# Graph attention, one batch per core: units in periods of four, an ending by query tile, and another lead-in

### What does this kernel compute?

```python
def _layernorm(x, axis=-1, eps=1e-05): ...
def _L0_gnn_ref(input_graph, adj, Wq, bq, Wk, bk, Wv, bv, beta):
    B, N, D, H = (8, 1024, 384, 12)   # as the inputs have them; HD = 32
    q = _split_heads(input_graph @ Wq + bq)
    k = _split_heads(input_graph @ Wk + bk)
    v = _split_heads(input_graph @ Wv + bv)
    scores = jnp.einsum('bhqd,bhkd->bhqk', q, k) / jnp.sqrt(HD)
    adj_e = adj[:, None, :, :]
    scores = scores + beta * adj_e
    scores = jnp.where(adj_e > 0, scores, -9000000000000000.0)
    probs = jax.nn.softmax(scores, axis=-1)
    out = jnp.einsum('bhqk,bhkd->bhqd', probs, v)
    return out.transpose(0, 2, 1, 3).reshape(...)
h = jnp.maximum(_layernorm(x, axis=-1), 0.0)
x = x + _L0_gnn_ref(h, adj, Wq, bq, Wk, bk, Wv, bv, beta)
```

### What was edited?

The 96 units are worked in 24 rounds of four, and each engine's program is written per round. A group's product with V, four visits of two key tiles before, is now two visits of four key tiles, one in each round. The order of the transposes is such that halves of different units follow each other. The three late blocks of Q are made whole, one in each of the first three rounds, and their low parts are made by VectorE; ScalarE's second copy and GpSimd's subtraction go. The last group runs its four heads of one query tile, then of the other, and its product, output, division, addition and store are made for each tile by itself, in PSUM banks of the scores.

In the lead-in the first key block is made in two column halves (two tiles of h each), the first half's high parts ahead of the turning of tiles 2 and 3; the term with the weight's low part comes last. The second Q block is ahead of the first block of the second half of the columns. VectorE, not GpSimd, makes the low parts of the first two thirds of Wk.

```diff
-INVERT_AT, WEIGH_AT, MOVE_AT, TURN_AT, DIVIDE_AT = 3, 2, 10, 12, 13
-STEPS = UNITS + DIVIDE_AT
-
+LAST_UNITS = UNITS - GROUP_UNITS
+
+ROUND = 4
+ROUNDS = UNITS // ROUND
+WEIGH_FROM = 3
...
-BLOCK_ORDER = ((K0, 0), (Q0, 0), (K0, 1), (K1, 0), (Q0, 1), (K1, 1), (K0, 2), (K1, 2), (Q0, 2),
+BLOCK_ORDER = ((K0, 0), (Q0, 0), (K0, 1), (Q0, 1), (K1, 0), (K1, 1), (K0, 2), (K1, 2), (Q0, 2),
                (Q1, 0), (Q1, 1), (Q1, 2))
 FIRST_OF_HALF1 = BLOCK_ORDER.index((K1, 0))
-TURN_DURING = BLOCK_ORDER.index((K0, 1))
+TURN_DURING = BLOCK_ORDER.index((Q0, 1))
+LOW_LAST = (0, 2, 1)
+FIRST_TILES = 2
...
-    return PAIR * pair + r % PAIR, r // PAIR, r % PAIR
-
-
-def due(step, after):
-
-    n, r = divmod(step - after + 1, GROUP_UNITS)
-    return n - 1 if r == 0 and 1 <= n <= GROUPS else None
+    h, s = divmod(r, PAIR)
+    if u >= LAST_UNITS:
+        s, j = divmod(u - LAST_UNITS, GH)
+        h = H - GH + j
+    return PAIR * pair + s, h, s
...
+def visit(q):
+
+    w = q - WEIGH_FROM
+    return divmod(w, 2) if 0 <= w < 2 * (GROUPS - 1) else None
+
+
+def finished(q):
+
+    n, half = divmod(q - WEIGH_FROM, 2)
+    return n if half == 1 and 0 <= n < GROUPS - 1 else None
...
-                    sp.wait_ge(last_res_done, 1)
-                    sp.dma_start(rows(out, pair)[:, :, D - P:D], x_res[:, :, D - P:D]).then_inc(out_st, DMA)
+                    for s in range(PAIR):
+                        sp.wait_ge(last_res_done, s + 1)
+                        sp.dma_start(rows(out, pair)[:, s, D - P:D], x_res[:, s, D - P:D]).then_inc(out_st, DMA)
...
-            for c in range(KC):
-                if c == 1:
-                    invert_std(2)
-                pool.wait_ge(wk_hi, piece(c) + 1)
-                cols = slice(P * c, P * (c + 1))
-                nc.gpsimd.tensor_tensor(wk[:, 1, :, cols].bitcast(f32r), w_raw[0][:, :, cols], wk[:, 0, :, cols],
-                                        ALU.subtract).then_inc(wk_lo, 1)
+            invert_std(2)
+
+            pool.wait_ge(wk_hi, len(W_PIECES))
+            pool.wait_ge(xn_done, NT)
+            cols = slice(P * (KC - 1), P * KC)
+            nc.gpsimd.tensor_tensor(wk[:, 1, :, cols].bitcast(f32r), w_raw[0][:, :, cols], wk[:, 0, :, cols],
+                                    ALU.subtract).then_inc(wk_last_lo, 1)
...
+            for q in range(ROUNDS):
+                u = ROUND * q
+                exponentials(u)
+                n = finished(q)
                 if n is not None:
                     move_o(n)
-                if 0 <= step - 2 < UNITS and moves_half1(step - 2) == "act":
-                    move_pt(step - 2, 1)
-                if 0 <= step - 1 < UNITS and moves_half0(step - 1) == "act":
-                    move_pt(step - 1, 0)
-                if step < LATE_V:
-                    copy_v(NT - LATE_V + step)
-                m = late_block(step)
-                if m is not None:
-                    stage_high(m)
-                    stage_full(m)
+                if q == 0:
+                    copy_v(NT - LATE_V)
+                exponentials(u + 1)
+                if q == 0:
+                    copy_v(NT - 1)
+                if q < WEIGH_FROM:
+                    stage_high(EARLY_BLOCKS + q)
+                move(u - 2)
+                move(u - 1)
+                move(u)
+                exponentials(u + 2)
+                move(u + 1)
+                exponentials(u + 3)
+            move(UNITS - 2)
+            move_o(GROUPS - 2)
+            move_last_o(0)
+            move(UNITS - 1)
+            move_last_o(1)
...
+            split_wk(0)
+            split_h(2)
+            split_h(3)
+
+            dve.wait_ge(b_mm, 1)
+            nc.vector.tensor_copy(b_k[:], ps_s[:, 3, 0:KC]).then_inc(b_moved, 1)
+            nc.vector.tensor_scalar(nbq[:], ps_s[:, 3, KC:2 * KC], -SCALE, None, ALU.mult).then_inc(b_moved, 1)
             statistics(4)
             statistics(5)
-            split_h(2)
-            split_h(3)
+            split_wq(0)
             statistics(6)
             statistics(7)
             moments(2)
-            split_wq(0)
-
-            dve.wait_ge(b_mm, 1)
-            nc.vector.tensor_copy(b_k[:], ps_s[:, 3, 0:KC]).then_inc(b_moved, 1)
-            nc.vector.tensor_scalar(nbq[:], ps_s[:, 3, KC:2 * KC], -SCALE, None, ALU.mult).then_inc(b_moved, 1)
+            split_wk(1)
             for t in range(TPH, NT):
                 normalise(t)
+            split_wq(1)
             stage_low(0)
-            split_wq(1)
-            stage_low(1)
             for t in range(TPH, NT):
                 split_h(t)
+            stage_low(1)
             stage_low(2)
+            stage_low(3)
+            split_wq(2)
+            stage_low(4)
             dve.wait_ge(wv_hi, 1)
             nc.vector.tensor_tensor(wv[:, 1].bitcast(f32r), w_raw[2][:], wv[:, 0], ALU.subtract).then_inc(wv_lo, 1)
-            stage_low(3)
             dve.wait_ge(beta_ld, DMA)
             nc.vector.tensor_scalar(nbeta[:], nbeta[:], -1.0, None, ALU.mult).then_inc(c_neg, 1)
             dve.wait_ge(c_neg, 1)
-            for m in range(4, EARLY_BLOCKS):
+            for m in range(5, EARLY_BLOCKS):
+                if m - 5 < DVE_MASKS:
+                    make_mask(m - 5)
                 stage_low(m)
...
+            for q in range(ROUNDS):
+                u = ROUND * q
+                masked_max(u)
+                masked_max(u + 1)
+                move(u - 2)
+                move(u - 1)
+                masked_max(u + 2)
+                move(u)
+                if q < WEIGH_FROM:
+                    stage_low(EARLY_BLOCKS + q)
+                masked_max(u + 3)
+                move(u + 1)
+                n = finished(q)
                 if n is not None:
                     invert_sums(n)
-                n = due(step, DIVIDE_AT)
-                if n is not None:
                     divide(n)
-                    if n == GROUPS - 1:
-                        add_x(n)
+            move(UNITS - 2)
+            invert_sums(GROUPS - 2)
+            invert_last_sums(0)
+            move(UNITS - 1)
+            invert_last_sums(1)
+            divide(GROUPS - 2)
+            for s in range(PAIR):
+                divide_last(s)
+                add_last_x(s)
...
+            def project_first(n, tiles):
+
+                a, b = TERMS[n]
+                pe.wait_ge(wk_lo if a else wk_hi, 1)
+                pe.wait_ge(h_lo if b else h_hi, tiles.stop)
+                for i in range(KC):
+                    last = nc.tensor.matmul(ps_s[:, 0, P * tiles.start:P * tiles.stop], wk[:, a, i, 0:P].bitcast(f32r),
+                                            hT0[:, b, i, tiles.start:tiles.stop].bitcast(f32r),
+                                            start=(n == i == 0), stop=(n == LOW_LAST[-1] and i == KC - 1))
+                if n == LOW_LAST[-1] and tiles.stop == TPH:
                     last.then_inc(kq_mm, 1)
...
+            def weigh_last_values(s):
+                pe.wait_ge(max_done, UNITS - 1)
+                for k in range(NT):
+                    if k % TPH == 0:
+                        pe.wait_ge(pt_moved[k // TPH], LAST_UNITS + GH * (s + 1))
+                    for j in range(GH):
+                        h = H - GH + j
+                        last = nc.tensor.matmul(ps_s[HD * j:HD * (j + 1), s, 0:P], v[:, k, HD * h:HD * (h + 1)],
+                                                pT[turned_to(LAST_UNITS + j)[0]][:, k, s], start=(k == 0), stop=(k == NT - 1))
+                last.then_inc(last_pv_done, 1)
+
+            def turn_last_output(s):
+                pe.wait_ge(last_o_moved, s + 1)
+                pe.wait_ge(max_done, UNITS)
+                nc.tensor.transpose(ps_s[:, 2 + s, 0:P], oT[(GROUPS - 1) % 2][:, s], ident[:]).then_inc(last_ot_done, 1)
...
             warm(WARM_UP)
-            for t in range(TPH):
+            for t in range(FIRST_TILES):
                 turn_h(t)
                 warm(WARM_AFTER[t])
-            for m in range(EARLY_BLOCKS):
-                for n in range(len(TERMS)):
+            for n in LOW_LAST[:-1]:
+                project_first(n, slice(0, FIRST_TILES))
+            for t in range(FIRST_TILES, TPH):
+                turn_h(t)
+            turn_biases()
+            project_first(LOW_LAST[-1], slice(0, FIRST_TILES))
+            for n in LOW_LAST:
+                project_first(n, slice(FIRST_TILES, TPH))
+            for m in range(1, EARLY_BLOCKS):
+                for i, n in enumerate(order_of_terms(m)):
                     project_kq(m, n)
-                    if m == 0 and n == len(TERMS) - 1:
-                        turn_biases()
-                    if m == TURN_DURING and n < 2:
-
-                        for t in (TPH + 2 * n, TPH + 2 * n + 1):
+                    if m == TURN_DURING and i < 2:
+
+                        for t in (TPH + 2 * i, TPH + 2 * i + 1):
                             turn_h(t)
             for t in range(NT - LATE_V - 1):
                 project_v(t)
```

(149 more changed lines are left out.)

108 lines of the change are left out of this document (60 added, 48 removed).

### Where does the old version spend its time?

The page is one execution under the profiler, slowest core; times in us unless marked ns, Lnnn a source line. Parts: engine busy times, 40 slices in busy tenths (PEclk is TensorE's granted clock), DMA queues, the critical chain, the costliest instruction groups (busy, mean ns, idle before and its releaser), DMA issues.

```text
span 245.8 us, 5351 instructions; the slowest of 8 cores (244.7 to 245.8 us)
## 1 busy us (share of the span) xinstructions
PE 236.3 (96%) x1991; PEld 179.9 (73%) x1991; DVE 208.0 (85%) x373; ACT 185.3 (75%) x331; POOL 89.7 (37%) x77
## 2 busy tenths in 40 slices
PE   7599999999999999999999999999999999999993
PEld 7477889987867676776767677677777767777751
DVE  2989773688879999999999999999999999999931
ACT  2436330489979888988889888898988989898840
POOL 2255999312279018868100395931010010100100
PEclk9979999999999999999999999999999999999998
DMA  5987799984200200110456702003000000030001
GB/s 143 280 296 155 201 231 213 233 205 109 79 0 0 89 0 3 19 70 0 152 128 148 170 12 85 3 0 112 19 1 4 0 3 0 33 98 3 0 4 64
DMA packets 11462, 20.67 MB, mean 84 GB/s; under 512 B 1958, under 2 KB 7340, under 8 KB 11436
## 3 DMA queue, kind: packets, MB, share of 16 engines
q1 hardware_dynamic: 9804, 15.61, 24.5%
q0 software_dynamic: 1632, 4.72, 6.9%
HBM read 9.31 MB, written 1.57 MB: 44 GB/s over the span
## 4 chain that ended last, share of the span: by engine, by line
PE 86%; DVE 6%; ACT 2%; issue 2%; DMA 1%; POOL 0%; SPq 0%; DVEq 0%; ACTq 0%
PE ps_t L789 35%; PE ps_o L808 19%; PE ps_s L767 18%; PE ps_s L730 6%; PE ps_o L747 3%; PE ps_t L747 3%; DVE xb L543 2%; DMA xb<-in_x 1%; PE ps_t L817 1%; DVE hT L549 1%; PE ps_o L730 1%; ACT prob L486 1%; DVE prob L633 1%; DVE stats L529 1%; ACT pT L497 1%
## 5 line engine op out<-in xcount | busy, mean ns | idle before, releaser
L486 ACT ACTIVATE prob<-prob,nmax 128x1024 f32<-128x1024 f32 x96 | 110.7, 1153 | 30.0 <-DVE nmax L633 29.1
L633 DVE CUSTOM_DVE_ANT_0 prob<-ps_s,mask 128x1024 f32<-128x1024 f32 x96 | 116.0, 1210 | 0.0
L789 PEld LDWEIGHTS ps_t<-ident,prob 128*128 128x128 f32 x768 | 89.0, 140 | 32.7 <-issue 19.3
L789 PE MATMUL ps_t<-ident,prob 128*128 128x128 f32 x768 | 111.0, 275 | 0.8 <-ACT pT L497 0.8
L646 DVE COPY pT<-ps_t 128x512 f32<-128x512 f32 x96 | 66.2, 689 | 15.4 <-PE ps_t L789 14.8
L767 PE MATMUL ps_s<-ks,qs 96*128 96x512 f32 x192 | 67.4, 432 | 0.0
L497 ACT COPY pT<-ps_t 128x512 f32<-128x512 f32 x96 | 54.6, 570 | 0.8 <-PE ps_t L789 0.8
L808 PE MATMUL ps_o<-pT,v 128*32 128x256 f32 x768 | 51.0, 385 | 0.6 <-issue 0.6
L385 POOL TENSOR_TENSOR x_res<-o_sb,x_res 128x256 f32<-128x256 f32 x11 | 8.0, 729 | 100.6 <-DVE o_sb L661 100.6
L808 PEld LDWEIGHTS ps_o<-pT,v 128*32 128x32 f32 x768 | 20.4, 109 | 16.8 <-issue 8.3
L767 PEld LDWEIGHTS ps_s<-ks,qs 96*128 96x128 f32 x192 | 29.9, 191 | 0.9
(11 more groups left out here) (64 smaller groups left out, 151.2 us busy)
## 6 DMA issues: line engine op xcount, KB each, us to landing
ks<-k_stage SPq DMA_DIRECT2D x36, 128.0 KB, 3.5
adj_t<-in_adj POOLq DMA_DIRECT2D x6, 512.0 KB, 3.7
qs<-xb SPq DMA_DIRECT2D x12, 192.0 KB, 3.1
qs<-xb POOLq DMA_DIRECT2D x24, 64.0 KB, 3.1
x_res<-in_x SPq DMA_DIRECT2D x4, 384.0 KB, 3.5
out<-x_res SPq DMA_DIRECT2D x3, 384.0 KB, 2.8
mask<-in_adj SPq DMA_DIRECT2D x2, 512.0 KB, 9.7
xb<-in_x SPq DMA_DIRECT2D x4, 192.0 KB, 3.8
```

The source lines that it names most:

```text
L486: nc.scalar.activation(p[:], p[:], ACT.Exp, bias=nmax[pair % 2][:, s, h:h + 1], scale=-1.0, accum_out=rsum[pair % 2][:, s, h:h + 1]).then_ ...
L633: nc.vector.tensor_tensor_reduce(out=prob[u % P_SLOTS][:], in0=ps_s[:, b:b + 2, :], in1=mask[t % (2 * PAIR)][:].rearrange("p (a n) -> p a ...
L789: last = nc.tensor.transpose(ps_t[T_BANK[u, half]][:, 0, P * k:P * (k + 1)], prob[u % P_SLOTS][:, cols], ident[:])
```

### How long did it take before?

| what | value |
|---|---|
| time, median of 3 runs | 247.92 us |
| time of the profiled execution | 247.63 us |
| its span on the slowest core | 245.8 us |
| TensorE (PE) busy | 236.3 us, 96% of the span |
| VectorE (DVE) busy | 208.0 us, 85% |
| ScalarE (ACT) busy | 185.3 us, 75% |
| GpSimd (POOL) busy | 89.7 us, 37% |
| chain that ended last, share on PE | 86% |
| of it transposes of probabilities, products with V, scores | 35%, 19%, 18% |

### Did it help?

New time over old: 0.976, so faster.

The changed kernel takes 241.8 us (median of 4 runs, 241.64 to 242.77) against 247.96 us (4 runs, 247.85 to 248.06): 0.976 of the time before, 95% interval 0.9734 to 0.9786.

What follows compares the result with a forecast made beforehand. TensorE was taken to set the pace between 69 and 229 us, VectorE's floor close by at 10.3 us of gain. Gains of 5 + 0.5 + 1.2 + 1.3 = 8 us gave 240.0 us, 8 times in 10 between 236.5 and 244.5.

Steps and rivals of the forecast that it cites:

- Rounds of four: Units between 69 and 229 us: a round falls from 7.8 to about 7.45 us, 7 us in some 20 rounds, counted as 5.
- changes between kinds of matmul: TensorE in four units: nine switches between transposes, scores and products instead of twelve, each estimated at about 0.1 us.
- new waits: Rounds: with three engines almost level and two score slots and three banks, some waits return, so 5 us count, not 7.
- the floor close by: Units: VectorE, busy 149.69 us where TensorE has 159.81 of 160.00, limits the gain to 10.3 us.
- The first three rounds: Start of the units: the first three rounds, with whole Q blocks, give about 0.5 us.
- The lead-in: Before the units: a block moved ahead fills a wait of about one block's time, while splits load VectorE; 1.2 us gain.
- a block moved ahead of the wait for the second half's low parts: Lead-in: this block fills about one block's time on TensorE; with VectorE's extra load counted, 1.2 us of gain.
- more splits would delay VectorE: Lead-in: the splits load VectorE further, already busy 10.36 of 11.40 us; counted within the 1.2 us of gain.
- a clock of 0.85 in the lead-in: Lead-in: TensorE's clock was read as 0.85 in the profile of the kernel before; no gain of its own was given.
- The ending: After the last unit: 48 of the final product's instructions run alone for 2.80 us; working by tile gains 1.3 us.
- The mechanism: Ending: the first tile's part runs under the last unit's moves and the tail behind it is halved; 1.3 us.

### Why was the prediction right in its sum, and where its terms were off?

The prediction was 240.0 us (236.5 to 244.5); 241.8 was measured, faster by 6.2 us where 8 were forecast. Direction and range held, the terms less so: the rounds and their first three were put 3.2 us too high together, the lead-in and the ending 1.4 too low, so that the sum is off by less than its terms, which is in part luck.

**The main cause.** The gain has three separate sources, read at the same marks in both traces: the first scores start 2.0 us earlier, the way from the first to the last scores is 2.2 us shorter (185.8 against 188.0 us on every core), and the ending is 1.9 us shorter. About 0.4 us of the last figure belong to the way, because four transposes more are done at the last scores. The three add: with the old lead-in put back the changed kernel took 243.7 us with the way unchanged, and with the old ending put back 242.9 us, again with the way unchanged. The rounds were not put back alone; their share is what the marks leave.

**Rounds of four, forecast 5 us: the term was too large, 3.3 us (about 3.6 for the same work).** The prediction counted nine changes between kinds of matmul in a round instead of twelve, priced one at about 0.1 us, let a round fall from 7.8 to 7.45 us, worth 7 us in all, and gave back 2 for new waits. From the 13th unit's scores to the last ones 162.7 us became 159.4, and a round 7.79 became 7.60. Where an output is turned in the round (7.90 to 7.62 us), products take 1.86 instead of 2.00 us and the transposes 3.31 instead of 3.46, but the scores 2.32 instead of 2.22: a pair ahead of the product now takes 0.65 us to the next start, where one ahead of transposes takes 0.55. So the three kinds together give 0.2 us and not 0.35; the rest of the 0.28 is the output's own transposes, 0.13 instead of 0.22 us. Without an output the gain is 0.09 us (7.68 to 7.59), because TensorE there waits for VectorE's maximum. With a quarter of VectorE's moves left out these waits went, but the way fell by 1.2 us only, to 184.6. So a round is held at up to 7.53 us by TensorE itself, and only some 0.1 us of the 7.60 is VectorE's; the prediction had taken VectorE's busy time, at 10.3 us of gain, for the floor close by. The Trainium skill, page "TensorEngine Tiling (Array Packing)", Key Properties, says that a change of the tiling mode drains TensorE. The rows agree that a lone product costs more than one in a row (1.00 against 0.93 us for 16 instructions), but these 0.07 us are about a tenth of the 0.6 us that a round lost with a badly placed product.

The count of changes was also the wrong thing to count. The kernel before with four key tiles in a visit has two changes fewer in four units and took 261.7 us (four units 8.4 us); the changed kernel with its visit cut in two has two more and took 265.3 (8.8 us). In both, TensorE's busy time fell, to 147.65 and 145.04 of 156 us, with waits for maxima, for moves and for banks. As the timelines read, the order of the four units makes room for the large visit: the transposes that other engines wait for stand together behind it, with a whole visit's time for VectorE and ScalarE to do maxima and exponentials. No run changed the order of the transposes alone, so this reading isn't shown.

**The first three rounds, forecast a gain of 0.5 us: a loss of 1.0.** The prediction saw TensorE making a whole Q block in a row and overlooked that VectorE now makes the block's low part, 0.74 us, ahead of the maximum that the next round's second scores wait for. These scores waited 0.58 to 0.81 us behind each of the three rounds. With the low part cut to an eighth of its columns the stretch to the 13th unit's scores fell from 26.4 to 25.5 us, as good as the 25.4 of before, the way behind it, where the third wait lies, by another 0.5, and the whole kernel to 240.3 us.

**The lead-in, forecast 1.2 us: 2.0.** The prediction gave the whole gain to one step, a block moved ahead of the wait for the second half's low parts. By the marks that stretch did gain 1.2 us: from the second block's start to V it takes 18.0 us instead of 19.2, and behind the moved block 36 matmuls follow without a wait, where TensorE stood 0.57 us for VectorE's low parts. Another 1.1 us lie ahead of it and were not in the prediction: the first key block, begun on two tiles of h instead of four, starts at 9.3 us instead of 11.8, and the second block at 13.3 instead of 14.4. About 0.4 us go again between V and the first scores (8.25 instead of 7.83 us), in a wait whose cause the profile doesn't name. These are differences of two traces; the lead-in's edits were not tried one by one.

The prediction feared that more splits would delay VectorE. In one operation the opposite happened: VectorE normalises four tiles in 1.65 us instead of 3.04, since GpSimd no longer subtracts beside it.

The prediction also read a clock of 0.85 in the lead-in. In the trace of the kernel before two of the eight cores had a low one: core 2 was granted 0.58 and 0.56 (close to the lower of the two levels, 1.2 of 2.4 GHz) from 11.95 to 15.90 us, after TensorE had been busy 1.16 of the 2.95 us ahead, and core 5 0.53 from 11.5 to 14.0 us. It didn't set the time of the first scores, which stood at 42.20 and 41.41 us on these two and at 41.1 to 42.2 on the six with 1.00; the stretch from the second block to V took 18.4 and 18.1 us there, against 19.2 to 19.8. Over the executions timed with the old lead-in (22, eight cores each), 75 of 176 readings of a core's mean clock are below 0.995, with the new one (20 executions) none of 160.

**The ending, forecast 1.3 us: 1.9 by the mark, about 1.5 for the same work.** The mechanism held. The split by tile gives 1.0 of it: with the old ending put back TensorE waits 0.22 us for VectorE's last move and 0.49 us for ScalarE's last copy, and with the split the last move and the first tile's copy run under a product. The rest, which the prediction didn't see, comes with the rounds: the group before the last is multiplied ahead of the last transposes, and a wait of 0.43 us for ScalarE's move is gone.

### What carries over to other kernels?

Before switching costs are counted, write down for each engine where its next wait ends: with in-order engines and few slots, moving 1 us of work in each round to a place that another program doesn't expect cost 14 and 23 us here, and a round with three switches fewer was 0.2 us shorter (7.60 against 7.79 us for four units). Mark the same work in both traces (the first and last of a repeated unit), count what is done ahead of each mark, and take differences per stretch; a gain of 6 us that looked like one thing was three, with a loss of more than 1 us in it. When a small operation goes from one engine to another, look at what it stood in front of, not only at its length.

### What did the runs show of the hardware?

VectorE's tensor_scalar on 128x384 f32 in SBUF took 0.47 us alone and up to 1.21 us beside GpSimd's tensor_tensor. In the kernel before (core 2), two of the four operations in a row took 1.17 us each, one to each of GpSimd's two subtractions, while GpSimd's took 1.01 and 1.13 us; the least that such a subtraction took on any core was 0.99. The Trainium skill, page "SBUF — State Buffer", section "SBUF: two separate sides", says that VectorE's fast modes and GpSimd take a shared pair of ports as an exclusive lock for a whole instruction; the rows agree, one VectorE operation finishing behind each of GpSimd's.

The changed kernel shows the wait on either side, between GpSimd's remaining subtraction and VectorE's split of Wq (scalar_tensor_tensor, 0.55 us). Where VectorE started first, by 0.23 to 0.24 us on seven cores, its split took 0.55 us and the subtraction 1.19 to 1.20. On core 1 GpSimd started first; there the subtraction took 1.00 us and the split 1.05:

```profile
17.41 1.00 POOL L378 TENSOR_TENSOR wk<-w_raw,wk 128x384 fp32r<-128x384 f32 x1 [1.83 <-DVE xb L564]
17.78 1.05 DVE L590 SCALAR_TENSOR_TENSOR wq<-w_raw,wq 128x384 fp32r<-128x384 f32 x1 [0.52 <-ACT wq L439]
```
